# Graph-network kernel: the one-hots of the count matrix made for four tiles at a time by one two-tensor comparison

### What is the reference?

```python
h = relu(layernorm(x))                       # x: 1250 x 512
# two mean-aggregation layers over 21,250 edges (src, dst), dst sorted
summed = segment_sum(h[src], dst, 1250)
cnt    = segment_sum(ones,   dst, 1250)
h = relu(summed / max(cnt, 1)[:, None] @ Wl.T + bl + h @ Wr.T)
...
# then a message-passing layer with edge features, a gated recurrent update and a normalisation
```

### What was edited?

Four tiles' pairs of one-hots are written by one `tensor_tensor` comparison, with the four tiles innermost: 448 x 4 f16 elements in each partition, against `numbers` (each number four times) and `marks` (the keys of the four tiles, repeated over seven rows of 64). TensorE reads both operands with a step of four elements. The ring holds three such blocks, the sums use three PSUM banks, and a sum is added to `AT` four tiles after its last product. The source product starts at tile 48, with one step of eleven tiles where there were ten. Some vectors are loaded later (the ring lies on their space), and two key tables are made later.

```diff
-U_AT = 64
+U_TILES = [48 + 11 * n + k for n in range(NT) for k in (0, 3, 6, 9)]
+TB = 4
+ROWS = (P + NT * AW) // 64
+RB = 3
+ADD_AT = [GA * g + GA - 1 + TB for g in range(NA)]
...
-            def tile_hots(t):
-                if t >= RB:
-                    dve.wait_ge(S["hot_used"], t - RB + 1)
-                dve.tensor_scalar(hot_b[t % RB][:, :], iota16[:, 0:P], placeF[:, t:t + 1], None, ALU.is_equal)
-                dve.tensor_scalar(hot_k[t % RB][:, :], iota16[:, :], keyA[:, t:t + 1], None, ALU.is_equal)\
+            def one_hots_of(b):
+                if b >= RB:
+                    dve.wait_ge(S["hot_used"], TB * (b - RB + 1))
+                mark = marks[:, :, TB * b:TB * (b + 1)].unsqueeze(2).to_broadcast([P, ROWS, 64, TB])
+                dve.tensor_tensor(hots[b % RB][:, :, :].rearrange("p (r i) t -> p r i t", i=64),
+                                  numbers[:, :, :].rearrange("p (r i) t -> p r i t", i=64), mark, ALU.is_equal)\
                    .then_inc(S["hot_ready"], 1)
...
+            dve.tensor_copy(marks[:, 1:PLACE_ROWS, :],
+                            marks[:, 0:1, :].to_broadcast([P, PLACE_ROWS - 1, NB * TB]))
+            link(dve.tensor_copy(marks[:, PLACE_ROWS + 1:ROWS, :],
+                                 marks[:, PLACE_ROWS:PLACE_ROWS + 1, :].to_broadcast([P, ROWS - PLACE_ROWS - 1, NB * TB])))
...
             for t in range(FULL):
-                tile_hots(t)
-                if t >= GA + 1 and t % GA == 1:
-                    add_counts((t - GA - 1) // GA)
+                if t % TB == 0:
+                    one_hots_of(t // TB)
+                if t in ADD_AT:
+                    add_counts(ADD_AT.index(t))
...
             def count_tile(t):
                 g = t // GA
-                if t % GA == 0 and g >= 2:
-                    pe.wait_ge(S["a_added"], g - 1)
-                pe.wait_ge(S["hot_ready"], t + 1)
-                pe.matmul(psG[g % 2], hot_b[t % RB][:, :], hot_k[t % RB][:, :], start=t == TRIPLE_OF[g][0],
+                if t % GA == 0 and g >= 3:
+                    pe.wait_ge(S["a_added"], g - 2)
+                pe.wait_ge(S["hot_ready"], t // TB + 1)
+                hot = hots[t // TB % RB]
+                pe.matmul(psG[g % 3], hot[:, 0:P, t % TB], hot[:, P:ROWS * 64, t % TB], start=t == TRIPLE_OF[g][0],
...
+                if i == 0:
+                    pe.wait_ge(S["a_added"], NA - 1)
```

More of the change, by code:

```diff
@@ L51 @@
 TRIPLE_OF = [range(GA * g, min(GA * (g + 1), FULL)) for g in range(NA)]
-RB = 4
+TB = 4
+NB = -(-FULL // TB)
+ROWS = (P + NT * AW) // 64
+PLACE_ROWS = P // 64
+RB = 3
+ADD_AT = [GA * g + GA - 1 + TB for g in range(NA)]
 GENERAL_AT = 20
-U_AT = 64
+U_TILES = [48 + 11 * n + k for n in range(NT) for k in (0, 3, 6, 9)]
 GB = 5
@@ L157, in build_gnn @@
         W1b_lo = misc("W1b_lo", [P, D], f32r)
-        ring = Part(w1b_at, 4 * KB)
-        hot_b = [ring(f"hot_b{j}", [P, P], f16) for j in range(RB)]
-        hot_k = [ring(f"hot_k{j}", [P, NT * AW], f16) for j in range(RB)]
+        hots = [Part(w1b_at, 4 * KB)("hots0", [P, ROWS * 64, TB], f16)]
         W1b_done = Part(w1b_at, 4 * KB)
@@ L193, in build_gnn @@
         u_all = Part(u_at, 20 * KB)("u_all", [P, NT, D], f32)
+        unused = Part(u_at, 20 * KB)("unused", [P, 2, D], f32)
         rows = Part(feat_at, 40 * KB)
@@ L253, in build_gnn @@
         va = [tmps(f"va{j}", [P, D], f32) for j in range(2)]
+        hots.append(Part(tmp_at, 4 * KB)("hots1", [P, ROWS * 64, TB], f16))
         ht_at = tmps.at
@@ L258, in build_gnn @@
         keyed = Part(za_at, 4 * KB)
-        iota16 = keyed("iota16", [P, NT * AW], f16)
         placeF = keyed("placeF", [P, TC], f32)
         keyF = keyed("keyF", [P, TC], f32)
-        keyA = keyed("keyA", [P, NA * GA], f32)
         from_w = keyed("from_w", [P, NWA], f32)
@@ L278, in build_gnn @@
         B_b = bias("B_b", [P, D], f32)
+        one_hots = Part(bias_at, 10 * KB)
+        hots.append(one_hots("hots2", [P, ROWS * 64, TB], f16))
+        numbers = one_hots("numbers", [P, ROWS * 64, TB], f16)
+        marks = one_hots("marks", [P, ROWS, NB * TB], f16)
         sage_done = Part(bias_at, 4 * KB)
@@ L285, in build_gnn @@
         psT = [bank[6], bank[7]]
-        psO = bank[4][:, 0:NT * AW]
-        psG = [bank[2][:, 0:NT * AW], bank[3][:, 0:NT * AW]]
+        psO = bank[0][:, 0:NT * AW]
+        psG = [bank[b][:, 0:NT * AW] for b in (2, 3, 4)]
         psQ = [ps[:, 2 * j * D:2 * (j + 1) * D] for j in range(QB)]
@@ L356, in _ @@
             stage_weights("Wl0")
-            sp.wait_ge(S["x_loaded"], 32)
+            sp.dma_start(b2col[:, :], b2.rearrange("(k p) -> p k", p=P), allow_slow_non_contiguous=True)\
+              .then_inc(S["bias_loaded"], 16)
+            stage_weights("Wr0")
+            stage_weights("Wl1")
+            sp.wait_ge(S["hot_used"], FULL)
             for t, a in ((bl0_b, bl0), (bl1_b, bl1), (b1_b, b1), (G_b, run_var), (B_b, beta)):
                 sp.dma_start(t[:, :], a.partition_broadcast(P)).then_inc(S["bias_loaded"], 16)
[L360 to L363, removed]
+            stage_weights("Wr1")
+            stage_weights("W1a")
             stage_weights("W2")
@@ L423, in _ @@
             pool.memset(xt[:, NT - 1, :], 0.0).then_inc(S["const"], 1)
-            pool.iota(iota16[:, :], pattern=[[1, NT * AW]], base=1, channel_multiplier=0,
+            pool.iota(numbers[:, 0:P, :], pattern=[[1, P], [0, TB]], base=1, channel_multiplier=0,
+                      allow_small_or_imprecise_dtypes=True)
+            pool.iota(numbers[:, P:ROWS * 64, :], pattern=[[1, NT * AW], [0, TB]], base=1, channel_multiplier=0,
                       allow_small_or_imprecise_dtypes=True)
@@ L501, in _ @@
                     act.wait_ge(S["sums_made"], n - 1)
-                act.activation(va[n % 2][:, :], xt[:, n, :], ACT.Copy, accum_out=sums[:, 0, n:n + 1])\
+                act.activation(unused[:, n % 2, :], xt[:, n, :], ACT.Copy, accum_out=sums[:, 0, n:n + 1])\
                    .then_inc(S["sums_made"], 1)
@@ L509, in _ @@
                     act.wait_ge(S["sums_made"], NT + n)
-                act.activation(va[n % 2][:, :], xt[:, n, :], ACT.Square, bias=sums[:, 1, n:n + 1],
+                act.activation(unused[:, n % 2, :], xt[:, n, :], ACT.Square, bias=sums[:, 1, n:n + 1],
                                accum_out=sums[:, 2, n:n + 1]).then_inc(S["sums_made"], 1)
@@ L745, in _ @@
             dve.wait_ge(S["const"], 2)
[L746 to L751, removed]
+            dve.tensor_scalar(marks[:, 0, :], bank[5][:, 256:256 + NB * TB], 1.0, None, ALU.add)
+            link(dve.tensor_tensor(marks[:, PLACE_ROWS, :].rearrange("p (g t) -> p g t", t=GA),
+                                   bank[5][:, 0:NA * GA].rearrange("p (g t) -> p g t", t=GA),
+                                   reach[:, 4, 0:NA].unsqueeze(2).to_broadcast([P, NA, GA]), ALU.subtract))
+            dve.tensor_copy(marks[:, 1:PLACE_ROWS, :],
+                            marks[:, 0:1, :].to_broadcast([P, PLACE_ROWS - 1, NB * TB]))
+            link(dve.tensor_copy(marks[:, PLACE_ROWS + 1:ROWS, :],
+                                 marks[:, PLACE_ROWS:PLACE_ROWS + 1, :].to_broadcast([P, ROWS - PLACE_ROWS - 1, NB * TB])))
             dve.tensor_copy(tab[0:1, 0:NA], reach[0:1, 2, 0:NA])
@@ L837, in add_counts @@
                     dve.wait_ge(S["at_zero"], NT)
-                if GA * g + GA + 1 > GENERAL_AT:
+                if ADD_AT[g] > GENERAL_AT:
                     dve.wait_ge(S["one_all"], 1)
                 o = AT[:, :, bass.ds(base, AW)]
-                dve.tensor_tensor(o, psG[g % 2].rearrange("p (s d) -> p s d", s=NT), o, ALU.add)\
+                dve.tensor_tensor(o, psG[g % 3].rearrange("p (s d) -> p s d", s=NT), o, ALU.add)\
                    .then_inc(S["a_added"], 1)
@@ L860, in general_way @@
             def general_way():
-                dve.wait_ge(S["a_added"], (GENERAL_AT - 1) // GA)
+                dve.wait_ge(S["a_added"], sum(t <= GENERAL_AT for t in ADD_AT))
+                dve.tensor_scalar(placeF[:, :], bank[5][:, 256:256 + TC], 1.0, None, ALU.add)
+                dve.tensor_scalar(keyF[:, :], bank[5][:, 0:TC], 1.0, None, ALU.add)
+                link(dve.tensor_scalar(from_w[:, :], from_w[:, :], narrow[:, 3:4], None, ALU.add))
                 windows_a, tiles_a = general_rounds(dve)
@@ L881, in general_way @@
                                                 skip_runtime_bounds_check_because="one of the two is zero")
-                        dve.tensor_scalar(one_b[:, :], iota16[:, 0:P], placeF[:, bass.ds(tile, 1)], None, ALU.is_equal)
+                        dve.tensor_scalar(one_b[:, :], numbers[:, 0:P, 0], placeF[:, bass.ds(tile, 1)], None, ALU.is_equal)
                         dve.wait_ge(S["one_step"], w * 4 + 4)
-                        dve.tensor_scalar(one_k[:, :], iota16[:, :], keyW[:, bass.ds(tile, 1)], None, ALU.is_equal)\
```

(10 more changed lines are left out.)

### Where does the old version spend its time?

The page is one execution under the profiler, slowest core; times in us unless marked ns, Lnnn a source line. Parts: engine busy times, 40 slices in busy tenths (PEclk is TensorE's granted clock), DMA queues, the critical chain, the costliest instruction groups (busy, mean ns, idle before and its releaser), DMA issues.

```text
span 807.6 us, 10332 instructions
## 1 busy us (share of the span) xinstructions
PE 740.9 (92%) x3461; PEld 579.1 (72%) x3461; DVE 571.0 (71%) x1064; ACT 331.4 (41%) x628; POOL 218.0 (27%) x222
## 2 busy tenths in 40 slices
PE   4457889999999998978999999999999899999996
PEld 2134446888888886766777777777778688788885
DVE  6799997565523545657999999999964452333797
ACT  9553101111220002426888888888843320211110
POOL 1000000000000002337777777777400000254322
PEclk9989999999999999998999999999999899999999
DMA  7111000100020302668888888888611010110343
GB/s 233 21 53 52 1 0 2 53 1 1 1 90 28 93 27 77 225 235 259 254 257 265 249 241 247 249 247 255 221 43 39 24 53 1 52 53 26 119 135 110
DMA packets 55926, 92.70 MB, mean 115 GB/s; under 512 B 5476, under 2 KB 27224, under 8 KB 55870
## 3 DMA queue, kind: packets, MB, share of 16 engines
q0 software_dynamic: 13360, 43.79, 17.6%
q1 hardware_dynamic: 36814, 37.82, 15.5%
q10 hardware_dynamic: 5696, 10.37, 3.6%
HBM read 81.53 MB, written 10.42 MB: 114 GB/s over the span
## 4 chain that ended last, share of the span: by engine, by line
PE 70%; DVE 14%; issue 11%; DMA 2%; DVEq 1%; ACT 1%; POOL 1%; SPq 0%; ACTq 0%; POOLq 0%
PE ps L1249 28%; PE ps L1387 5%; PE ps L1389 5%; PE ps L1388 5%; PE ps L1400 5%; PE ps L1401 5%; PE ps L1334 3%; PE ps L1333 3%; DVE hot_k L828 3%; PE ps L1473 3%; PE ps L1242 3%; DVE hot_b L827 2%; PE ps L1376 2%; DVE AT L841 2%; PE ps L1269 1%
## 5 line engine op out<-in xcount | busy, mean ns | idle before, releaser
L449 POOL DMA_INDIRECT gathered<-p_table,srcI x167 | 158.0, 946 | 69.1 <-issue 48.8
L994 DVE TENSOR_TENSOR ps<-ps,gathered 128x1024 f32<-128x1024 f32 x84 | 102.2, 1217 | 2.5 <-PE ps L1389 2.5
L436 POOL TENSOR_TENSOR xt<-x,h 128x512 f32<-128x512 f32 x10 | 13.1, 1322 | 330.5 <-ACT h L572 330.5
L1002 DVE SCALAR_TENSOR_TENSOR m_lo<-ps,m_hi 128x1024 fp32r<-128x1024 f32 x84 | 101.1, 1204 | 0.0
L592 ACT ACTIVATE m_hi<-ps 128x1024 fp32r<-128x1024 f32 x84 | 85.4, 1017 | 8.1 <-DVE ps L994 7.2
L1269 PE MATMUL ps<-hot_k,hot_b 128*128 128x320 f16 x166 | 50.7, 336 | 30.9 <-DVE hot_k L828 30.2
L1334 PE MATMUL ps<-u_lo,AT 128*128 128x512 f32 x200 | 77.8, 389 | 0.0
L1333 PE MATMUL ps<-u_hi,AT 128*128 128x512 f32 x200 | 77.8, 389 | 0.0
L1387 PE MATMUL ps<-W1b_hi,eaT_hi 128*128 128x512 f32 x167 | 73.6, 441 | 0.9 <-DVE m_lo L1002 0.7
L1400 PE MATMUL ps<-m_hi,hot 128*128 128x512 f32 x167 | 66.1, 396 | 0.9 <-DVE m_lo L1002 0.9
L1389 PE MATMUL ps<-W1b_hi,eaT_lo 128*128 128x512 f32 x167 | 66.8, 400 | 0.0
(11 more groups left out here) (244 smaller groups left out, 1620.9 us busy)
## 6 DMA issues: line engine op xcount, KB each, us to landing
ea<-in_edge_attr SPq DMA_DIRECT2D x41, 256.0 KB, 4.4
stage<-in_L_gnn_W_hh SPq DMA_DIRECT2D x3, 1024.0 KB, 5.6
stage<-in_L_gnn_W_ih SPq DMA_DIRECT2D x3, 1024.0 KB, 5.2
gathered<-p_table,srcI POOLq DMA_INDIRECT x167, 4.2
h_stash<-h ACTq DMA_DIRECT2D x10, 256.0 KB, 4.6
p_table<-va ACTq DMA_DIRECT2D x10, 256.0 KB, 3.5
xh_stash<-xt SPq DMA_DIRECT2D x10, 256.0 KB, 8.7
te<-h_stash SPq DMA_DIRECT2D x10, 256.0 KB, 3.9
```

The source lines that it names most:

```text
L449: pool.indirect_dma_start(out=gathered[b][:, j * D:(j + 1) * D], out_offset=None, in_=p_table[:, :], in_offset=bass.IndirectOffsetOnAxis(a ...
L994: dve.tensor_tensor(psQ[n % QB][:, 0:k], psQ[n % QB][:, 0:k], gathered[n % GB][:, 0:k], ALU.add)\
L1002: dve.scalar_tensor_tensor(m_lo[n % MB][:, 0:w], psQ[n % QB][:, 0:w], 0.0, m_hi[n % MB][:, 0:w].bitcast(f32), ALU.max, ALU.subtract).then_ ...
```

### How fast was the old version?

| | |
|---|---|
| Time, median of 3 runs | 807.38 us (805.87 to 810.66) |
| The profiled execution: time, span | 809.43 us, 807.6 us |
| PE, DVE, ACT, POOL busy over the span | 92%, 71%, 41%, 27% |
| Granted TensorE clock, mean | 0.983 |
| First and last start of a count product (L1269) | 14.4 us, 128.2 us |

### What did the forecast say?

The prediction took VectorE to bound the counting stage, with TensorE next; 10 us over 100 tiles and 6 us over 66, less 1 us, were put at about 14 us saved, giving 793 us, 785 to 803 in 8 of 10 cases.

### What happened to the run time?

About level: a run takes 0.32% less time than it did.

The kernel after the change takes 804.84 us (median; 803.40 to 807.72) where it took 807.38 us: a ratio of 0.9968, interval 0.9958 to 0.9977. It is faster by 0.3%, about 2.5 us. The forecast was 793 us, with a range of 785 to 803 us.

The account below looks back on a forecast made before the run.

Parts of the forecast that it names:

- VectorE bounds the counting stage before the change: Counting stage, 100 to 120 us: VectorE busy 19.93 of 20 us, TensorE 17.04, at full clock.
- One comparison of 1,792 elements takes about 1.0 us: VectorE's one-hots for four tiles: between 0.47 and 2.2 us, taken as about 1.0, saving 0.12 us per tile.
- TensorE becomes the next bound: Counting with source products: twelve matmuls at 0.23 us and eleven count products at 0.20, 5.0 us per eleven tiles.
- a side case, near 807 us: TensorE's operand reads: a step of four halves its reading, leaving the kernel near 807 us; no separate chance given.
- Some friction: Counting with source products: allowance raising TensorE's 0.45 us per tile to an expected 0.47.
- 5 us net from the first 66 tiles: Tiles before the last 100: perhaps 6 us gained, less 1 us for copying marks and the late wait for last sums.
- 10 us, 6 and less 1: Whole saving: 10 us over 100 tiles, 6 us over the 66 before, less 1 us; put together as about 14 us.

### Why was the prediction wrong: about half of the missing time is TensorE's strided read, half VectorE waiting in its own queue?

The change was forecast to take 14 us off, to 793 us; it took off about 2.5 us, to 804.84 us. **Main cause:** two costs of about equal size ate what VectorE saved. The moving operand of the count product, read with a step of four elements, takes TensorE twice as long as an adjacent one (0.29 us per matmul, 0.147); and VectorE waits for a source product's high part just before the block of one-hots that TensorE needs next. With adjacent reading alone the kernel took 799.7 us, with the low part made four tiles later alone 800.3 us, and with both 792.9 us.

Point by point:

- **VectorE bounds the counting stage before the change: right.** It was busy 19.93 of 20 us.
- **One comparison of 1,792 elements takes about 1.0 us: right.** The trace shows 1.08 us, 1.7 elements per ns. The Trainium skill, "VectorE: DVE Perf Modes", section "Side-by-side", lists two elements per cycle for a two-tensor operation on 16-bit data with unit step, and its total of about 1,224 ns for 2,048 elements is the same 1.7 per ns, so the trace agrees. VectorE's load fell as forecast: in 100 to 120 us it is busy 16.35 us, and no longer the bound.
- **TensorE becomes the next bound: right, at the wrong price.** This step failed. The forecast put a count product at 0.20 us, and so 5.0 us for one source product and eleven count products. That was a third of a row of 0.60 us in the trace before the change, where the operands lay adjacent, and a wait for one-hots stood within it: two products without one took 0.29 us there, 0.145 each. With the step of four it is 0.29 us each, and 12 x 0.235 + 11 x 0.29 = 6.0 us, 0.55 us per tile instead of 0.45, beside 0.57 before the change. Over ten source products that is 10 us, all that this stretch should have given. Taking the step out alone gave back only about 6 us, since TensorE then waited 11.6 us for one-hots between 50 and 130 us, where it had waited 5.2. Making only the moving operand adjacent brought the product to 0.147 us and the kernel to 798.8 us; making only the stationary one adjacent left 0.29 us and 804.6 us. The forecast named a halved reading as a side case, near 807 us. It came out that way on TensorE, but the range, which ended at 803 us, left no room for it. That 804.8 us lies close to 807 is in part luck: with the step kept and VectorE's low part made later the kernel took 800.3 us.
- **"Some friction": mis-sized.** The forecast allowed 0.02 us per tile, 2 us. VectorE takes the low part four tiles after the last step of a source product. After the change it runs ahead of TensorE, so it gets there before ScalarE is done, waits, and makes the next block of one-hots late; at three of the source products the chain of waits leaves TensorE for 2.4 to 3.9 us, and TensorE itself waits up to 2.6 us at once. Before, VectorE was the slow one and never met this wait. With the low part taken eight tiles after that step, TensorE's waits from 60 to 126 us fell from 4.9 to 0.8 us and the kernel to 800.3 us. About 1.1 us more, by estimate, had gone to matmuls at a lower clock: the granted clock was 0.83 from 70 to 80 us, after the longest of these waits, and 1.00 with the low part later. That this wait lowered it is not shown apart.
- **5 us net from the first 66 tiles: about 3 us came.** The first count product starts at 15.9 us instead of 14.4, since it waits for a whole block (1.1 us) and the marks. By the 19th addition to the count matrix the change is 3.0 us ahead (60.1 us, 63.1 before), and the first stretch in which the chain leaves TensorE for the low part, from 64.8 to 68.6 us, with the lower clock after it, then took most of that (74.6 us at the 25th addition, 75.3 before). The granted clock from 20 to 40 us, 0.65 in one run and 1.00 in another, made no difference there. The forecast's own terms, 10 us, 6 and less 1, come to 15 us and not to the 14 it took; that changes nothing here.
- **The vectors that are now loaded late cost nothing that reaches the end.** VectorE waits 4.8 us for them after counting, but TensorE, which bounds that stretch, waits 1.0 us between 120 and 150 us, and that for a block of one-hots.

Without the two costs the kernel took 792.9 us, against 793 forecast. That the number is met is luck in part: VectorE, busy 19.81 of 20 us between 80 and 100 us, bounds that kernel at about 0.44 us per tile (an estimate from its 96 matmuls, 23 to eleven tiles), where the forecast had TensorE at 0.47. Reading adjacent elements mixes the tiles' one-hots, so this kernel shows where the time went and is none to use; the one with only the low part made later leaves nothing out of the work, and took 800.3 us. A layout that gives TensorE adjacent moving columns and VectorE its fast comparison was not tried.

### What carries over to other kernels?

When a layout is turned to suit one engine, price the reader again: a matmul's duration, read from a trace in which its moving operand lies adjacent, need not hold for a stepped one. When a bound moves from one engine to another, go through every wait in the queue of the engine that has become fast: a wait that it never met while it was late now stands ahead of work that others need, and moving it a few tiles later was worth more here (about 6 us) than the change itself (2.5 us).

### What did the runs show of the hardware?

- A moving f16 operand of 320 columns with a step of four elements took 0.29 us per matmul in a chain, 1.1 columns per ns, and 0.147 us, 2.2 columns per ns, when adjacent, both at a granted clock of 1.00 (the upper level, 2.4 GHz). The Trainium skill, "Advanced Engine Details and Errata", section "SBUF Cachelines", says that accesses which stay on a 16-byte line run at full speed, and that at least two hits on a line are needed to absorb the access latency. A step of four f16 elements is 8 bytes, and makes two hits on a line. The measurement differs: here the moving operand was read at half the rate.
- The same step on the stationary operand lengthened the weight load from 99 to 117 ns (medians, 82 to 120 us, granted clock 1.00), and the kernel took as long with it as without (804.8 and 804.6 us).
